# Eight extra 512-column matmuls ahead of the first row tile of an expert layer

**Trace summary.** How to read it: one execution, slowest core, us unless ns; L and a number is a source line. 1 busy time by engine, 2 the same in 40 slices (tenths; PEclk the granted TensorE clock), 3 DMA queues, 4 the chain that set the end, 5 groups by cost and what they waited for, 6 DMA issues and landing times.

```text
span 612.3 us, 10589 instructions
## 1 busy us (share of the span) xinstructions
PE 546.3 (89%) x3403; PEld 485.0 (79%) x3403; DVE 426.3 (70%) x1051; ACT 371.1 (61%) x837; POOL 363.3 (59%) x314
## 2 busy tenths in 40 slices
PE   6699999999999999999999999999998875599920
PEld 5688988889898989898988889898877744499920
DVE  3656867686768686776767686867677785656646
ACT  3555757575657575565757574756677644267744
POOL 3785665648375748584766648474786206436652
PEclk9989999999999999999999999999999899789975
DMA  7413133322132222313131313132543204355443
GB/s 231 104 35 96 35 79 35 96 51 73 50 106 60 53 61 70 78 35 96 36 78 35 95 36 80 44 78 64 144 120 113 78 26 151 100 131 172 148 145 112
DMA packets 62196, 52.53 MB, mean 86 GB/s; under 512 B 14032, under 2 KB 51936, under 8 KB 62144
## 3 DMA queue, kind: packets, MB, share of 16 engines
q1 hardware_dynamic: 59344, 45.43, 28.4%
q0 software_dynamic: 2256, 6.17, 2.6%
q10 hardware_dynamic: 544, 0.26, 0.1%
HBM read 23.76 MB, written 11.30 MB: 57 GB/s over the span
## 4 chain that ended last, share of the span: by engine, by line
PE 73%; DVE 6%; ACT 6%; issue 5%; POOL 5%; DMA 3%; SPq 1%; ACTq 0%; DVEq 0%; POOLq 0%
PE turn L1290 9%; PE O L83 7%; PE O L82 7%; PE O L81 6%; PE S L1276 5%; PE S L1274 5%; PE S L1273 5%; PE C L81 4%; PE C L83 4%; PE C L82 4%; PE S L81 4%; PE S L82 4%; PE S L83 4%; POOL rows_in L626 3%; ACT PT_full L716 2%
## 5 line engine op out<-in xcount | busy, mean ns | idle before, releaser
L555 POOL TENSOR_TENSOR xa<-xa,x_place 128x512 f32<-128x512 f32 x62 | 80.3, 1295 | 124.5 <-DMA xa<-xa 124.5
L945 DVE TENSOR_TENSOR PT_diag<-turn,PT_diag 128x128 fp32r<-128x128 f32 (+3 forms) x128 | 62.1, 485 | 75.6 <-ACT PT_diag L716 75.5
L716 ACT ACTIVATE PT_diag<-turn 128x128 fp32r<-128x128 f32 (+3 forms) x128 | 55.8, 436 | 95.5 <-PE turn L1290 94.5
L725 ACT ACTIVATE probs<-probs,neg_max 128x128 f32<-128x128 f32 (+7 forms) x128 | 99.5, 777 | 14.5 <-DVE neg_max L933 12.9
L933 DVE CUSTOM_DVE_ANT_0 probs<-S,mask 128x128 f32<-128x128 f32 (+7 forms) x128 | 95.9, 749 | 10.0 <-PE S L1276 10.0
L1290 PE MATMUL turn<-ident_a,probs 128*128 128x128 f32 x576 | 88.5, 277 | 6.9 <-ACT probs L725 4.6
L559 POOL TENSOR_TENSOR rotated<-rotated,xa 128x512 f32<-128x512 f32 x62 | 82.8, 1336 | 9.2 <-POOL xa L555 0.5
L1290 PEld LDWEIGHTS turn<-ident_a,probs 128*128 128x128 f32 x576 | 69.0, 142 | 16.0 <-ACT probs L725 6.3
L1273 PE MATMUL S<-KT,QT 128*128 128x128 f32 (+2 forms) x192 | 67.5, 353 | 0.0
L1274 PE MATMUL S<-KT,QT 128*128 128x128 f32 (+2 forms) x192 | 64.9, 342 | 0.0
L1276 PE MATMUL S<-KT,QT 128*128 128x128 f32 (+2 forms) x192 | 55.4, 342 | 0.0
(11 more groups left out here) (284 smaller groups left out, 1621.6 us busy)
## 6 DMA issues: line engine op xcount, KB each, us to landing
xa<-xa SPq DMA_DIRECT2D x128, 128.0 KB, 2.4
x_rows<-rows_in SPq DMA_DIRECT2D x31, 128.0 KB, 2.1
rows_in<-zero_row SPq DMA_DIRECT2D x14, 256.0 KB, 3.2
raw_v<-L_attn_w_av SPq DMA_DIRECT2D x16, 128.0 KB, 2.4
raw_o<-L_attn_w_ao SPq DMA_DIRECT2D x16, 128.0 KB, 2.7
raw<-L_ffn_Wu SPq DMA_DIRECT2D x16, 128.0 KB, 2.2
raw<-L_ffn_Wg SPq DMA_DIRECT2D x16, 128.0 KB, 2.4
raw<-L_ffn_Wd SPq DMA_DIRECT2D x16, 128.0 KB, 2.5
```

The costliest lines, as they stand in the source:

```text
L716: nc.scalar.activation(out, turn_ps[k % 2][:, 0:n * P].rearrange("p (a b) -> p a b", a=n), ACT.Copy).then_inc(turn_hi, 1)
L725: nc.scalar.activation(probs[:, i % 4, 0:w], probs[:, i % 4, 0:w], ACT.Exp, scale=-1.0, bias=neg_max[:, i:i + 1], accum_out=row_sum[:, i:i ...
L945: nc.vector.tensor_tensor(turned_place(1, (i - 2) % NT, part)[0], turn_ps[k % 2][:, 0:n * P].rearrange("p (a b) -> p a b", a=n), hi.bitcas ...
```

**Old kernel.**

- median of 3 runs: 614.3 us (613.85 to 615.46)
- profiled execution: 614.11 us, span 612.3 us
- TensorE matmul busy: 546.3 us (89%)
- mean granted clock: 0.959
- stages from TensorE's rows: shared expert and turning back end at 530.6 us; row tiles from 533.5 us

**Computes.**

```python
logits = flat @ router_w.T
_, topk_idx = jax.lax.top_k(logits + router_bias, TOPK)      # TOPK = 2
...
for e in range(N_EXPERTS):
    h = jax.nn.silu(flat @ Wu[e]) * (flat @ Wg[e])
    out = out + combine[:, e:e + 1] * (h @ Wd[e])
for s in range(N_SHARED):
    out = out + jax.nn.silu(flat @ Su[s]) * (flat @ Sg[s]) @ Sd[s]
```

**Patch.** After `turn_back()` TensorE's program gets eight matmuls of 128 by 128 weights with 512 columns. Each reads the first layer's transposed rows, writes a PSUM bank that `turn_back` and its copies are done with, and waits for nothing; nobody reads what they write before it is written anew.

```diff
+        def filler(count, bank):
+
+            for k in range(count):
+                pe.matmul(bank, x1T[0][:, 0, 0:P], x1T[0][:, 0, 0:W], start=True, stop=True)
+
         def turn_back():
...
         down(2)
         down(3)
         turn_back()
+        filler(8, Y_ps[1][1])
```

**Forecast.** TensorE was taken to set the pace from 535.2 us on, after waiting for the first tile's load. Cutting 5.9 us of work to 3.5 us gains 2.4 us, 2.1 us after waits, for 612.2 us, range 611.4 to 614.4.

**After the run.** New time over old: 0.9979, so close to no change.

The changed kernel takes 612.62 us in the median of 22 executions (611.14 to 614.75), the kernel before 614.0 us in as many (612.15 to 616.24). The ratio is 0.9979, 95% interval 0.997 to 0.9988: about 1.3 us, or 0.2%, faster (0.7 to 1.8 us by the interval; the two medians differ by 1.4 us). The traced execution took 611.92 us, its span is 610.1 us.

A forecast was written before the change was run, and what follows sets the result against it.

The forecast's parts named there:

- what the gain is: First row tiles after TensorE's idle 2.90 us: the filler brings only the clock, which was expected mostly to stay up.
- the filler's own cost: Gap before the first tile: eight matmuls take about 1.9 us, end near 532.5 us, and cost nothing on the path.
- The way to a slower kernel: Filler starting at half clock takes some 3.7 us, holds the first tile up 0.8 us: 615.1 us; slower 0.04.
- the gain where the clock holds: First tiles: 5.9 us of back-to-back work takes 3.5 us, gaining 2.4 us, or 2.1 us after waits.
- waits of the filling pipeline: First tiles: waits on copies and loads may keep some of the 2.4 us gain, leaving 2.1 us.
- Nothing gave it back: Behind the first tiles: the gain lasts, as TensorE's tiles lead straight to the last store.
- the gain of the typical execution: Whole kernel: the clock mostly stays up, gaining 2.1 us, for 612.2 us; faster 0.58.
- this danger: Gap before the first tile: about a microsecond of remaining idle, with the first-copies wait, drops the clock; nothing changes; same 0.38.

**Why the prediction was right in the main, and which term was too large.**

**Right: what the gain is.** The main cause of the 1.3 us is TensorE's clock. Before, the engine sat idle for 2.9 us ahead of the first row tile, the clock fell to half, and the first tiles ran at it: 7.58 us from the turn (the transposition on TensorE) of tile 0 to that of tile 4. With the eight matmuls in the gap and the clock at full, the same stretch took 5.59 us. With the same eight instructions cut to 64 columns, the clock fell as before, the stretch took 7.35 us and the kernel 613.68 us, a ratio of 1.0 (0.9985 to 1.0015). So it is the clock, and instructions in the gap are not enough to keep it: the wide ones were busy for 2.09 us of it, the narrow ones for 1.06 us.

**Right in four of five traces: the filler's own cost.** The eight matmuls were to take 1.9 us and to end near 532.5 us, ahead of the rows, so that they cost nothing. In the first trace they took 2.09 us and ended at 532.39 us, and the first turn came at 533.28 us. In a second trace TensorE's work ahead of the filler ended later and the rows were there earlier, at 532.93 us; the filler ended at 533.11 us and held the first tile up by 0.29 us. The way to a slower kernel, a filler that starts at half clock and takes 3.7 us, was not seen: it took 2.09 us in each of the five traces of the changed kernel.

**Nearly right: the gain where the clock holds.** The prediction left 1.6 us of waiting for the first copies as it was, cut 5.9 us of products to 3.5 us, and took 0.3 us off the gain of 2.4 us for waits of the filling pipeline, which left 2.1 us. The wait measured 534.94 - 533.28 = 1.66 us, the products 538.87 - 534.94 = 3.93 us, and the gain 7.58 - 5.59 = 2.0 us. Nothing gave it back, as forecast: 71.2 us remained from there to the end in both traces.

**Too large: the gain of the typical execution.** The prediction expected the clock "mostly to stay up", and its likeliest time took the whole 2.1 us. The median gained 1.3 us (0.7 to 1.8 us by the interval). That the forecast of 612.2 us lies within 0.5 us of the measured 612.62 us is in part luck: the kernel before came to 614.0 us and not to the 614.3 us from which it was counted.

The clock did mostly stay up, in four of five traces of the changed kernel. What the prediction left out of its size is that the gap differs between executions: it took it from one trace, where the filler leaves about a microsecond. The gap is set by two chains that do not move together, the shared expert on TensorE and the scatter on GpSimd and its queue, and the first turn came 2.0 to 4.0 us after turning the shared expert's output back to rows had ended in the eleven traces, 2.0 us where the filler held it up. In the fifth trace of the changed kernel turning back ended 0.3 us later than in the first, but the first turn came 1.2 us later (534.48 against 533.28 us). The rows were there 1.79 us behind the filler, the clock fell, and the stretch took 6.47 us, so that only 1.1 us, about half of the gain, was left. The prediction had named this danger for about a microsecond of remaining idle time: behind eight matmuls the clock held with 0.16 to 1.01 us, and behind twelve it fell with 1.28 us.

This one fall does not account for the whole difference. Four gains of 2.0 us and one of 1.1 us make 1.8 us in the mean, an estimate from these traces at the upper end of the interval, and the 0.29 us of hold-up in one of the five take only 0.06 us off it. Whether the clock falls in more than one of five executions, or the kernel before loses less in some of its own than in the two traced, is not shown, and neither is chance excluded. Nor does a longer filler settle it: twelve matmuls gained no more than eight (612.71 us), and with twelve and four more behind the first turns the kernel took 612.67 us, ratio 0.9992 (0.9977 to 1.0006), though the clock held in its trace.

The Trainium skill, page "TensorE: Matmul & The Clock Gate", section "What's actually happening", says that half rate is the default which activity releases, and that the monitor behind it runs freely and does not start anew with the kernel, so that the point of change varies from run to run. The traces agree that the point varies: in the earlier long wait of TensorE for the shared expert's hidden rows the clock of the kernel before fell about 2 us after the last matmul in one trace (515.54 to 517.5 us) and nearly 5 us after it in another (516.18 to 520.8 us), and that of the changed one about 5 us after it (515.38 to 520.6 us).

**What to carry to other kernels.**

Idle time of the bottleneck engine ahead of a dense stage can cost twice: here the wait of 2.9 us, and 2.0 us by the slower clock of the stage behind it. So read the granted clock of the first microseconds after such a wait. Work that nobody reads kept the clock here, at no cost where it ended before the awaited data was there, and at 0.29 us where it did not; eight narrow matmuls, half as long busy, did not keep it. Size such work, and its gain, by the spread of the gap over several executions: between the first two traces the gain was 2.0 us, in the median 1.3 us, and where the gap was long (4.0 us) even twelve matmuls let the clock fall.

**What the runs showed that was not expected.**

The stretch from the turn of tile 0 to that of tile 4 fell into three groups in eleven traces: 5.59 to 5.62 us, 6.47 to 6.48 us, and 7.35 to 7.58 us, with a mean clock of 1.00, 0.89 and 0.79 over the same 16 us. So the loss came in steps and did not grow smoothly with the idle time: 1.28 us ahead of the first turn, behind twelve matmuls, cost as much as 2.76 us behind four. And the clock could fall behind the gap, when the first products were running already: in the last trace of the changed kernel the first turn came at 534.48 us, the first product at 536.14 us, and the clock fell in the stretch from 536.45 us. The timeline's row of that product and three stretches of the same trace, the clock third from the end:

```profile
536.14 0.38 PE L81 MATMUL turn<-weights,xtT 128*128 x1 [0.77 <-DVE xtT L1163]
```

```profile
535.60:536.45 0.85, 0.31 (x2) 0.32 (x3) 0.64 (x2) 0.19 (x1) 0.00 (x0) 1.00 1.32 66
536.45:537.30 0.85, 0.85 (x7) 0.85 (x6) 0.00 (x0) 0.00 (x0) 0.00 (x0) 0.60 0.68 5
537.30:538.15 0.85, 0.85 (x6) 0.85 (x5) 0.29 (x1) 0.57 (x2) 0.00 (x0) 0.50 0.86 14
```
